# Four 32-row low-rank matmuls ahead of every fourth group, and reordered stage ends, in an eight-core Mamba and FFN kernel

**Profiler page.** One profiled execution on the slowest core, in us unless ns is written; L12 is line 12 of the kernel. 1 busy time (PEld: TensorE's weight loads), 2 busy tenths in 40 slices (PEclk: granted clock), 3 DMA queues, 4 the chain that ended last, 5 costly groups with the idle time before them and its releaser, 6 DMA issues.

```text
span 4306.8 us, 67454 instructions; the slowest of 8 cores (4289.6 to 4306.8 us)
## 1 busy us (share of the span) xinstructions
PE 4203.0 (98%) x21312; PEld 1941.8 (45%) x21312; DVE 1885.8 (44%) x3278; ACT 1450.7 (34%) x2483; POOL 965.3 (22%) x1179
## 2 busy tenths in 40 slices
PE   6999999999999999999999799999999999999996
PEld 3444444444444444444444344444444444444443
DVE  0256666666666666666663243322212211221122
ACT  0035555555555555555553021111110222122213
POOL 1024444444444444444444100000000000000000
PEclk9999999999999999999999999999999999999998
DMA  9767777767777686777745876768785888567757
GB/s 164 162 110 128 120 123 122 124 121 125 122 125 123 119 129 117 126 126 117 126 93 114 202 210 187 203 193 225 213 215 171 218 211 217 161 222 220 225 175 230
DMA packets 546966, 692.67 MB, mean 161 GB/s; under 512 B 269432, under 2 KB 388856, under 8 KB 519992
## 3 DMA queue, kind: packets, MB, share of 16 engines
q1 hardware_dynamic: 442344, 292.57, 29.3%
q0 software_dynamic: 39904, 177.91, 28.7%
q10 hardware_dynamic: 64368, 217.87, 14.9%
HBM read 646.35 MB, written 223.87 MB: 202 GB/s over the span
## 4 chain that ended last, share of the span: by engine, by line
PE 94%; DMA 3%; SPq 1%; ACT 1%; DVE 0%; issue 0%; POOL 0%; ACTq 0%; another core or an unknown queue 0%; DVEq 0%; POOLq 0%
PE PS L745 50%; PE PS L842 39%; PE PS L790 1%; DMA AR<-xt 1%; SPq L548 1%; PE PS L804 1%; PE PS L811 1%; PE PS L798 1%; DMA out_tm<-AR 1%; PE PS L833 1%; DMA AR<-z_sp 1%; PE PS L755 0%; PE PS L866 0%; DMA AR<-wu_bf 0%; DMA hbc_sp<-AR 0%
## 5 line engine op out<-in xcount | busy, mean ns | idle before, releaser
L745 PE MATMUL PS<-AR 128*128 128x512 bf16 x10240 | 2256.1, 379 | 24.2 <-DMA AR<-xt 22.6
L842 PE MATMUL PS<-AR 128*128 128x512 bf16 x8192 | 1795.2, 380 | 30.6 <-DVE AR L1192 29.1
L745 PEld LDWEIGHTS PS<-AR 128*128 128x128 bf16 x10240 | 1001.7, 98 | 1218.2 <-issue 29.8
L842 PEld LDWEIGHTS PS<-AR 128*128 128x128 bf16 x8192 | 802.2, 98 | 1000.5 <-issue 44.2
L1192 DVE TENSOR_TENSOR AR<-PS,AR 128x512 f32<-128x512 f32 x256 | 177.0, 691 | 1276.3 <-PE PS L842 1236.6
L1112 DVE SCALAR_TENSOR_TENSOR AR<-AR 128x256 f32<-128x256 bf16 x1152 | 578.2, 510 | 172.2 <-ACT AR L888 88.9
L1050 DVE CAST AR<-PS 128x512 bf16<-128x512 f32 x320 | 219.5, 686 | 354.6 <-PE PS L745 354.0
L1345 POOL TENSOR_TENSOR AR<-AR 128x512 f32<-128x512 f32 x128 | 161.7, 1263 | 928.2 <-DVE AR L1155 928.2
L1368 POOL DMA_DIRECT2D AR<-loraB_st x16 | 7.9, 492 | 1593.7 <-PE PS L842 1593.7
L1127 DVE TENSOR_SCALAR AR<-PS 128x512 f32<-128x512 f32 x256 | 164.9, 686 | 305.0 <-PE PS L790 305.0
L975 ACT ACTIVATE AR<-AR 128x512 f32<-128x512 f32 x128 | 104.0, 814 | 541.6 <-DVE AR L1192 472.2
(11 more groups left out here) (98 smaller groups left out, 1968.6 us busy)
## 6 DMA issues: line engine op xcount, KB each, us to landing
AR<-win_t POOLq DMA_DIRECT2D x160, 512.0 KB, 8.3
AR<-wo_bf ACTq DMA_DIRECT2D x64, 1024.0 KB, 7.2
AR<-r_sp SPq DMA_DIRECT2D x256, 256.0 KB, 4.8
AR<-wu_bf ACTq DMA_DIRECT2D x64, 1024.0 KB, 7.0
wo_bf<-wout_t POOLq DMA_DIRECT2D x64, 512.0 KB, 9.2
wu_bf<-wup_t POOLq DMA_DIRECT2D x64, 512.0 KB, 9.2
AR<-xn SPq DMA_DIRECT2D x128, 256.0 KB, 4.5
r_sp<-AR ACTq DMA_DIRECT2D x128, 256.0 KB, 2.9
```

Source lines behind the costliest of these rows:

```text
L745: mm = e.matmul(ps[0:128, 0:TT], wcols(i, dc), xsl(it, dc), start=(dc == 0), stop=(dc == 31))
L842: mm = e.matmul(ps[0:128, 0:512], ych(c, dc), w[:, k * 512:(k + 1) * 512], start=(dc == 0 and mat == 0), stop=(dc == 31))
```

**Old kernel.**

| what | value |
|---|---|
| median of 3 runs | 4308.05 us (4306.22 to 5139.47) |
| the profiled execution, its own time | 4308.4 us |
| its span on the slowest core | 4306.8 us (cores 4289.6 to 4306.8) |
| TensorE matmul busy | 4203.0 us, 98% |
| VectorE / ScalarE / GpSimd busy | 1885.8 / 1450.7 / 965.3 us |
| granted TensorE clock, mean of each core | 0.992 to 0.994 |
| TensorE idle of the whole second stage ahead of L842, all releasers | 30.6 us |
| the chain that ended last, TensorE | 94% |

**Reference program.**

```python
proj = einsum('bld,pd->blp', x, in_proj_w)           # gate, hbc, dt
xBC  = silu(conv4(hbc) + conv_bias)                  # x, B, C
# scan over L: state = state*dA + dtx*B ; y = state.C + x*D
yn   = y * rsqrt(mean(y*y per 512) + 1e-5) * norm_weight * silu(gate)
out  = einsum('bli,di->bld', yn, out_proj_w)
x    = layernorm(x + out)                            # first end, mat 0
base = einsum('bth,oh->bto', x, W_up)
z    = einsum('nh,erh->ner', x, lora_A)              # 4 experts x rank 8
d    = einsum('ner,ehr->neh', z, lora_B)
delta = einsum('neh,ne->nh', d, one_hot(argmax(x @ gate_w.T + expert_bias)))
x    = layernorm(x + base + delta)                   # second end, mat 1
```

**Modification.** There are three parts. First, the low-rank term. `zm` and `bst` hold their 32 rows in all four quarters of the partitions (`zm` with another 128 tokens in each), and ahead of every fourth group of mat 1 four matmuls of 32 rows each, on the quarter c % 4, open the PSUM banks of this group and the next three; the padded matmul of each group goes. Second, the seam of the stages. The "gy" and "gm" steps of tiles 0 and 1 stand closer together, the gate work of tokens 512 to 1023 stands wholly ahead of group 4 rather than half of it ahead of group 0, two weight loads move behind groups 0 and 1, and the early scan steps start 3 quarter-groups later. Third, the end. Rows 8 to 10 of mat 1 (24 tiles) are loaded, scaled and stored by GpSimd in a loop of its own (`load_late`), rather than loaded by SyncE and scaled and stored by ScalarE; VectorE scales six rather than five of eight tiles of the last rows, and some semaphores are shared.

```diff
--- before.py
+++ after.py
@@ -238,7 +238,7 @@
     ag = bfv(O_AG, 2048)
     wlast = bfv(O_PH + 47104, 4096)
     xr = [f32v(o, 512) for o in (O_PH + 65280, O_PH + 67328, O_PH + 55296, O_PH + 69376)]
-    zm = bfv(O_PH + 57344, 2048)
+    zm = bfv(O_PH + 57344, 512)
     O_SM = O_PH + 61440
     rstd = [f32v(O_SM + 4 * i, 1) for i in range(32)]
     nmr = [f32v(O_SM + 128 + 4 * i, 1) for i in range(32)]
@@ -284,7 +284,9 @@
     d_lr = [sem(f"d_lr{i}") for i in range(3)]
     d_lo = [sem(f"d_lo{i}") for i in range(3)]
     d_ht = [sem(f"d_ht{i}") for i in range(2)]
-    d_zo = {key: sem("d_zo%d_%d" % key) for key in [(11, b) for b in range(6)] + [(12, 0), (12, 1)]}
+    d_zp = [sem(f"d_zp{i}") for i in range(4)]
+    d_zo = {(11, b): d_zp[b // 2] for b in range(6)}
+    d_zo.update({(12, b): d_zp[3] for b in range(2)})
     d_end = sem("d_end")
 
     v_cst, p_cst, a_cst, g_cst = sem("v_cst"), sem("p_cst"), sem("a_cst"), sem("g_cst")
@@ -307,7 +309,9 @@
     AY = Steps(sem("a_y"), "sq ln exp yr")
     GY = Steps(sem("g_y"), "xd stm yxd")
     v_seq = Seq(sem("v_seq"))
-    VS_free = sem("v_ones")
+    g_o = sem("g_o")
+    d_pl = [sem(f"d_pl{i}") for i in range(3)]
+    d_po = [sem(f"d_po{i}") for i in range(3)]
 
     a_gt, v_gt = sem("a_gt"), sem("v_gt")
     p_g, p_wf, v_r, v_bn, v_ag = sem("p_g"), sem("p_wf"), sem("v_r"), sem("v_bn"), sem("v_ag")
@@ -316,7 +320,6 @@
     v_o, a_o = sem("v_o"), sem("a_o")
     PH = Steps(sem("p_head"), "z tr")
     VH = Steps(sem("v_head"), "lgt max oh zt zm")
-    g_lz = sem("g_lz")
 
     NU = NCH * 8
     NKB = NBG * 8
@@ -373,7 +376,7 @@
 
 
     t_first = 4.0 * (hbc_done[0] + 1)
-    t_unit = [t_first + 14 + (4.0 * NM - t_first - 66) / NU * u for u in range(NU)]
+    t_unit = [t_first + 17 + (4.0 * NM - t_first - 69) / NU * u for u in range(NU)]
     steps = []
     for it in range(NT):
         beside = 4 if 0 < it < NT - 1 else 3
@@ -389,8 +392,8 @@
     steps += [(t_tab + (15 + 2 * k if k > 0 else 12), 1, ("E", k)) for k in range(NCH // 4)]
     steps += [(t_tab + 16 + 2 * k, 1, ("F", k)) for k in range(NCH // 4)]
     steps += [(t_tab + 24, 1, ("tab", 0)), (t_first + 1, 1, ("hb", 0)), (t_first + 1.1, 1, ("hb", 1))]
-    steps += [(t_first + 6 + k, 1, ("conv", k)) for k in range(6)]
-    steps += [(t_first + 7.3 + k, 1, ("tr", k)) for k in range(5)]
+    steps += [(t_first + 9 + k, 1, ("conv", k)) for k in range(6)]
+    steps += [(t_first + 10.3 + k, 1, ("tr", k)) for k in range(5)]
     steps += [(t_tab - 2, 1, ("mvz",)), (t_tab + 23.5, 1, ("mvw",)), (t_tab + 26.5, 1, ("mv", 0)), (t_tab + 26.6, 1, ("mv", 1))]
     for u, t in enumerate(t_unit):
         g, c = u // NCH, u % NCH
@@ -409,9 +412,9 @@
             steps.append((t, 1, ("tab", g + 1)))
 
     t_gate = 4.0 * (m_done[0] + 1)
-    steps += [(t_gate + 0.1 + 0.7 * ic, 1, ("gy", 0, ic)) for ic in range(0, 32, 2)]
-    steps += [(t_gate + 6.1 + 0.9 * ic, 1, ("gm", ic)) for ic in range(32)]
-    steps += [(t_gate + 22.7 + 0.7 * ic, 1, ("gy", 1, ic)) for ic in range(0, 32, 2)]
+    steps += [(t_gate + 0.1 + 0.35 * ic, 1, ("gy", 0, ic)) for ic in range(0, 32, 2)]
+    steps += [(t_gate + 6.1 + 0.6 * ic, 1, ("gm", ic)) for ic in range(32)]
+    steps += [(t_gate + 12.2 + 0.35 * ic, 1, ("gy", 1, ic)) for ic in range(0, 32, 2)]
     steps += [(4.0 * m_last[76] + 6, 2, ("gg", 0)), (t_gate + 1.0, 2, ("gg", 1))]
     steps += [(t_gate + 2.1 + 0.7 * ic, 1, ("gs", ic)) for ic in range(32)]
     steps += [(4.0 * (m_last[78 - k] + 1) + 0.05, 1, ("w2", k)) for k in range(2)]
@@ -443,8 +446,7 @@
         return mat == 1 and c >= 11
 
     gates_at = {G: [] for G in range(NG)}
-    gates_at[0] = list(range(32, 48))
-    gates_at[4] = list(range(48, 64))
+    gates_at[4] = list(range(32, 64))
     for n in range(64, 32 * NT):
         gates_at[8 + (n - 64) * 3 // 4].append(n)
 
@@ -466,7 +468,7 @@
     for k in range(8, 4 * NB):
         n, p = k // 4, w_prior(k)
         if p is None:
-            w_at[2 + (k - 8) if k < 11 else last_use[NB - 7]].append(k)
+            w_at[5 + (k - 8) if k < 11 else last_use[NB - 7]].append(k)
         elif first_use[n] <= last_use[p // 4] + 2:
             w_at[last_use[p // 4] - (p % 4 < 2)].append(k)
         else:
@@ -474,7 +476,7 @@
 
     jobs_at = {G: [] for G in range(NG)}
     now_at = {G: [] for G in range(NG)}
-    loaded = []
+    loaded, late = [], []
     G, room = 0, 0.0
     for mat in range(2):
         for c in range(16):
@@ -482,16 +484,20 @@
                 bs = range(8)
                 now_at[end_of[mat, c]] += [(mat, c, b) for b in bs]
                 continue
+            if (mat, c // 8) == (1, 1):
+                late += [(mat, c, b) for b in range(8)]
+                continue
             for b in range(8):
                 if G < end_of[mat, c] + 2:
                     G, room = end_of[mat, c] + 2, 0.0
                 jobs_at[G].append(len(loaded))
                 loaded.append((mat, c, b))
-                room += 0.8 if (mat, c // 8) != (1, 1) else 0.4
+                room += 0.8
                 if room >= 1.0:
                     room -= 1.0
                     G += 1
     NJ0 = 128
+    NJ = len(loaded)
     done_at = {j: G for G in jobs_at for j in jobs_at[G]}
     head_at = {done_at[32 * t + 31] + 3: t for t in range(NT)}
     G_of = {key: G for G, key in enumerate(group)}
@@ -524,7 +530,7 @@
         return sum(k % 3 == j % 3 for k in range(NJ0, j + 1))
 
     def on_vector(b):
-        return b in (0, 2, 4, 6, 7)
+        return b not in (2, 5)
 
     def now_count(c, b, vector):
 
@@ -538,7 +544,7 @@
     def zfree(e, c, b):
 
         if c >= 12 and b >= 6:
-            e.wait_ge(d_zo[(11, 2 * (c - 12) + b - 6) if c < 15 else (12, b - 6)], 16)
+            e.wait_ge(d_zp[c - 12], 32)
 
     def sync_prog(e):
         e.dma_start(cst, rows(cst_in, 512, 0, 128, 0, 512)).then_inc(d_cst, 16)
@@ -714,9 +720,10 @@
                 if on_vector(b):
                     store_now(e, c, b)
         for i in range(3):
-            e.wait_ge(d_lo[i], 16 * sum(j % 3 == i for j in range(NJ0, len(loaded))))
-        for key in d_zo:
-            e.wait_ge(d_zo[key], 16)
+            e.wait_ge(d_lo[i], 16 * sum(j % 3 == i for j in range(NJ0, NJ)))
+            e.wait_ge(d_po[i], 16 * (len(late) // 3))
+        for s in range(4):
+            e.wait_ge(d_zp[s], 32)
         e.wait_ge(d_end, 16 * (5 * 8 - len(d_zo)))
 
     def pe_prog(e):
@@ -814,6 +821,19 @@
         e.wait_ge(AY.sem, AY.all(NU))
         e.wait_ge(v_ev, NM)
 
+        def low_rank(G0):
+
+            for G in range(G0, G0 + 4):
+                mat, b, c = group[G]
+                s, r = block_of(mat, b, c) - 16, 32 * (c % 4)
+                e.wait_ge(v_r, G - 5)
+                if G < M1 + 8 or M1 + 64 <= G < M1 + 72:
+                    e.wait_ge(VH.sem, VH.at(c // 4, "zm"))
+                if first_use[s + 16] == G:
+                    e.wait_ge(d_bst[s % 2], 16 * (s // 2 + 1))
+                e.matmul(PS[G % 6][0:128, 0:512], zm[r:r + 32, c // 4 * 128:(c // 4 + 1) * 128],
+                         bst[s % 2][r:r + 32, :], start=True, stop=False)
+
         def product(G, q):
             mat, b, c = group[G]
             n = block_of(mat, b, c)
@@ -821,16 +841,11 @@
             if q == 0:
                 if G >= 6:
                     e.wait_ge(v_r, G - 5)
-                if mat == 1:
-                    if G < M1 + 8 or M1 + 64 <= G < M1 + 72:
-                        for i in range(2):
-                            e.wait_ge(d_ht[i], 64 * (c + 1))
-                        e.wait_ge(VH.sem, VH.at(c // 4, "zm"))
-                        e.wait_ge(g_lz, 3)
-                    s = n - 16
-                    if first_use[n] == G:
-                        e.wait_ge(d_bst[s % 2], 16 * (s // 2 + 1))
-                    e.matmul(ps[0:128, 0:512], zm[:, c * 128:(c + 1) * 128], bst[s % 2], start=True, stop=False)
+                if mat == 1 and (G < M1 + 8 or M1 + 64 <= G < M1 + 72):
+                    for i in range(2):
+                        e.wait_ge(d_ht[i], 64 * (c + 1))
+                if mat == 1 and G % 4 == 0:
+                    low_rank(G)
             if first_use[n] == G:
                 _, sm, value = wbuf(4 * n + q)
                 e.wait_ge(sm, value)
@@ -869,9 +884,7 @@
             if G - 1 in head_at:
                 t = head_at[G - 1]
                 e.wait_ge(VH.sem, VH.at(t, "zt"))
-                for q in range(4):
-                    mm = e.transpose(PB[0:32, q * 128:(q + 1) * 128], zt[:, q * 32:(q + 1) * 32], id128b)
-                mm.then_inc(PH.sem, 1)
+                e.transpose(PB[0:128, 0:128], zt, id128b).then_inc(PH.sem, 1)
 
     def act_prog(e):
         e.wait_ge(d_row, 64)
@@ -978,7 +991,7 @@
         e.wait_ge(VY.sem, VY.all(NU))
         e.wait_ge(GY.sem, GY.all(NU))
         e.wait_ge(PY.sem, PY.all(NU))
-        for k in range(2, 8):
+        for k in range(2, 6):
             load_w(e, k)
         for G, (mat, b, c) in enumerate(group):
```

(42 more changed lines are left out.)

**Predicted.** TensorE was taken to bound the second stage, with the end becoming the bound after the change. 4308 - 18 (low-rank term) - 30 (seam) + 12 (end) = 4272 us; predicted 4268 us, 8 times in 10 between 4238 and 4300.

**After the run.** Change in run time: +0.52%.

The changed kernel took 4332.53 us in the median of six runs (lowest 4324.57), against 4312.16 us for the kernel before beside it. The ratio is 1.0052, with a 95% interval of 1.0029 to 1.0075: slower by half a per cent, where about one per cent faster was forecast.

The account below looks back on a forecast made before the run.

Parts of the forecast that it names:

- the low-rank term: Second stage, TensorE: four 32-row matmuls side by side on their quarters replace four padded ones, saving 18 us; nothing if serial.
- the seam: Between the stages: nearly all of TensorE's 29.07 us eviction wait goes; with 4 us from faster matmuls, 30 us saved.
- the end: Behind TensorE's last matmul: GpSimd's 24 late tiles finish near 4320 us instead of 4307, giving back about 12 us.
- The loop: GpSimd at the end: each tile waits for the store of the tile before, 5 to 6 us each, 5.5 reckoned.
- The clock at the seam: The 326 matmuls behind the seam's wait took 0.231 us each instead of 0.216; another 4 us to be saved.
- The strongest way to slower: Quarters run serially, seam wait shifts to group 8, contention stretches the loop to 7.5 us per tile: about 4350 us.

**Why the prediction was wrong.**

**The main cause of the outcome.** The GpSimd loop at the end makes the kernel slower. It loads, scales and stores 24 tiles through three buffers, and ahead of scaling a tile it waits until the store of the tile before, issued a moment earlier, has landed. So 21 of the 24 tiles pay a store's whole landing: 77.3 us of waits, 5.7 us for a tile, 60 us behind TensorE's last matmul on the slowest core where there were 35, and 55 to 63 us over all eight. With only the load of a later tile moved behind the present tile's store, the stretch fell to 18 to 24 us and the time from 4325 us and more to 4285.6 and 4291.7 us. With the whole end as before it was 29 to 36 us, and the one time 4287.3 us. With the low-rank term and the loop but the passage between the stages (the seam) as before, the kernel was still slower than before, by 0.36% (0.20 to 0.52).

That is why the kernel lost. Why it lies 61 us above the forecast is mostly the seam, 43 us of it, then the end with 13 and the low-rank term with 6.

**The loop: mechanism right, size short.** The prediction named the wait for the tile before and reckoned 5.5 us for a tile; measured were 5.7. That this came so close is in part luck: it took 4.4 us for the landing, where the 21 waits were 3.7 us in the mean, 0.6 us for the scaling, where it was 0.77, and left out 0.57 us between the scaling and the issue of the store. The end was to cost 12 us and cost 25. Of the 13 us between, some 5 are the tiles (24 x 0.2), some 4 the landing of the last store, and some 4 the start, which came 81 us ahead of TensorE's end (4191.8 and 4273.2 us) in place of the 85 that were reckoned. The Trainium skill, DMA: Bandwidth & Descriptors, "Anatomy of one DMA — SWDGE (gpsimd) path", gives a fixed cost of about 2 us plus the bytes over 436 GB/s for one DMA from GpSimd, mostly the confirmation of the write. By that an estimate for 256 KB is 2.6 us, and this case nearly agrees: stores from GpSimd landed in 2.4 us once TensorE had stopped.

**The seam: the step that failed.** Before, TensorE stood 29 us because the eviction of the first group waited on VectorE behind 16 gate multiplications. The prediction let nearly all of this go, with 4 us of lower clock (5 by its own rates, 326 x 0.015), 30 us in all. The wait did go: on core 5 it was 29.07 us before and 1.1 after. Two things came in its place. First, the gate multiplications, now in one block of 32 ahead of group 4, end only while group 8 is at work. The prediction saw that group 8 needs them and took them to be in time since their loads start earlier. But VectorE makes one in 0.67 us and TensorE uses one in 0.22, so group 8 ran at VectorE's pace and lost some 10 us on core 5 and 5 to 16 us over the eight cores. So even the five cores that kept clear of the second trouble gained 18 to 24 us and not 30. Second, the prediction left out what the closer transposed loads do to others. On three of eight cores weight blocks came late; on the slowest they landed in 44.1 us in the median in place of 10.5 to 12.9, and TensorE stood 28.9 us for one. The device time is that of the slowest core, so the gain on five cores was worth nothing: the slowest core's first 128 groups took 12.8 us longer than those of the slowest core before, not 30 less. With the old spacing of the transposed loads and gate multiplications, in a kernel whose loop was mended, no core waited over 5.6 us for weights, the cores lay 15 to 21 us apart instead of 33 to 52, and the times were 4275 to 4281 us. With the order of the weight loads put back instead, two of three runs still had the cores 35 and 39 us apart. So the spacing is the cause of the late weights, as far as one trace and four times show; how it holds them up is open.

**The clock at the seam.** The share given to it was right in kind. With the 29 us of idle time, core 5's granted clock was 0.71 in the mean of 2460 to 2520 us; with the wait gone it was 0.91. But core 7 lost clock twice: 0.68 in 2420 to 2460 us, where it stood for the weight block, and 0.50 in 2520 to 2530 us, the 1.2 GHz level, amid the short waits of group 8.

**The low-rank term: right in kind, half as large again as measured.** Four matmuls of 32 rows in place of four padded ones were to save 18 us and saved 12: the ratio with this part alone is 0.9973 (0.9962 to 0.9983), and in the trace the 128 groups of mat 1 are 12.4 us shorter. The four on four quarters ran side by side and held TensorE for 0.33 us (0.25 to 0.31 had been reckoned), where four padded ones held it for 0.86. Two things were left out: the last four sets hold it longer, since quarters repeat in them (0.54 us in the two measured), and the 128 matmuls behind a set take 27.73 us (28.06 - 0.33) instead of 27.62 (28.48 - 0.86), 3 us over 32 sets. The Trainium skill, TensorE: Matmul & The Clock Gate, "Measured speedup vs the span model", gives 3.07 times for four such tiles; here it was 2.6 times (0.86 / 0.33) between full matmuls.

**The sum.** 4308 - 18 - 30 + 12 was forecast, 4272 us. On the slowest core it was 4306.8 + 0.8 (first stage) + 12.8 (seam) - 12.4 (low-rank term) + 25.4 (end) = 4333.4 us. The strongest way to slower had been put as a wait moved to group 8, serial quarters and a loop stretched to 7.5 us for a tile. The wait at group 8 came, in small pieces; the quarters ran side by side and the loop at its expected pace; the wait for weights behind the first 32 matmuls was not in it.

**What to carry to other kernels.**

When a loop on one in-order engine loads, works and stores, look at which store each load waits for: a wait on the one just issued makes every tile pay its full landing, and with the same load issued behind the present store a tile cost 4.0 us here in place of 5.7. Work taken off a busy engine onto an idle one moves into a chain of its own; compare tiles x period with the time left, on that engine, before counting the gain. Work moved out of the way of one wait has to be finished before its next user comes: compare the paces of the two engines there, not only the start. Where the time is that of the slowest of many cores, a gain that depends on how DMA queues interleave has to be read on every core and in several runs, since the one core that misses it sets the time.

**What the hardware showed beyond expectation.**

- Issuing a transposed load usually took SyncE about 1.3 us, but when the queues were full single ones held it much longer, up to 18.4 us before and 21.5 us after. On core 7 after, four took 44.6 us, and in that time weight blocks issued by ScalarE, on another queue, landed in 44.1 us in the median instead of 10.5 to 12.9.
- The same program on the same chip met this on some cores and not on others (three of eight in the profiled run of the changed kernel), though all run the same instructions.
- A store of 256 KB from GpSimd landed in 2.4 us at the quiet end, and in 4.7 us in the median in the kernel with the load behind the store; that kernel was still faster by 40 us.
